# Positions and token bias in the copy of h, and another order of scores, exponentials and value copies

**Profiler page.** The page is one execution under the profiler, slowest core; times in us unless marked ns, Lnnn a source line. Parts: engine busy times, 40 slices in busy tenths (PEclk is TensorE's granted clock), DMA queues, the critical chain, the costliest instruction groups (busy, mean ns, idle before and its releaser), DMA issues.

```text
span 168.0 us, 3349 instructions
## 1 busy us (share of the span) xinstructions
PE 159.6 (95%) x1296; PEld 131.8 (78%) x1296; DVE 88.2 (53%) x182; ACT 84.2 (50%) x135; POOL 63.4 (38%) x42
## 2 busy tenths in 40 slices
PE   6999989899999999999999999999999999999990
PEld 6422457699688698869988898898988989889980
DVE  1000448726446489594355548546545634645474
ACT  3001163746693997353528655266853664539020
POOL 3000002480068009778008805912940870611242
PEclk9999999999996999999999999999999999999999
DMA  5999000005000710080810081053021000000002
GB/s 182 383 420 422 31 4 4 4 4 190 1 0 2 290 42 2 2 326 0 287 45 0 0 274 58 0 193 135 0 99 42 0 0 0 0 2 0 4 23 70
DMA packets 4396, 14.87 MB, mean 88 GB/s; under 512 B 632, under 2 KB 1280, under 8 KB 4384
## 3 DMA queue, kind: packets, MB, share of 16 engines
q1 hardware_dynamic: 4192, 14.56, 23.5%
q10 hardware_dynamic: 192, 0.14, 0.3%
HBM read 14.30 MB, written 0.39 MB: 87 GB/s over the span
## 4 chain that ended last, share of the span: by engine, by line
PE 90%; DVE 4%; issue 2%; ACT 1%; POOL 0%; ACTq 0%; POOLq 0%
PE banks L894 22%; PE banks L901 10%; PE banks L873 7%; PE banks L874 6%; PE banks L883 6%; PE banks L882 6%; PE banks L875 6%; PE banks L704 4%; PE banks L697 4%; PE banks L732 3%; PE banks L768 3%; PE banks L709 2%; PE banks L753 1%; PE banks L802 1%; PE banks L714 1%
## 5 line engine op out<-in xcount | busy, mean ns | idle before, releaser
L894 PE MATMUL banks<-w_s,h_hi 128*128 128x384 f32 x192 | 58.5, 358 | 0.3 <-DVE acc L588 0.3
L568 DVE TENSOR_TENSOR h_lo<-banks,h_hi 128x512 fp32r<-128x512 f32 x48 | 33.0, 690 | 43.4 <-ACT banks L426 43.3
L424 ACT ACTIVATE h_hi<-banks,cols 128x512 fp32r<-128x512 f32 x48 | 33.2, 691 | 40.3 <-PE banks L883 40.2
L901 PE MATMUL banks<-w_s,h_lo 128*128 128x192 f32 x192 | 43.7, 255 | 0.0
L303 POOL TENSOR_TENSOR w_lo<-raw,w_hi 128x768 fp32r<-128x768 f32 x8 | 17.3, 2168 | 53.3 <-DVE w_hi L456 41.8
L894 PEld LDWEIGHTS banks<-w_s,h_hi 128*128 128x128 f32 x192 | 35.8, 188 | 1.8 <-issue 0.7
L901 PEld LDWEIGHTS banks<-w_s,h_lo 128*128 128x128 f32 x192 | 36.1, 190 | 1.2
L426 ACT ACTIVATE banks<-banks,cols 128x512 f32<-128x512 f32 x48 | 31.5, 657 | 0.0
L314 POOL TENSOR_TENSOR w_s<-raw,w_s 128x1152 fp32r<-128x1152 f32 x8 | 21.4, 2673 | 7.3 <-DVE w_s L460 6.7
L873 PE MATMUL banks<-xa_hi,w_hi 128*128 128x512 f32 x48 | 19.9, 415 | 0.2 <-ACT xa_hi L411 0.2
L874 PE MATMUL banks<-xa_hi,w_lo 128*128 128x512 f32 x48 | 19.4, 403 | 0.0
(11 more groups left out here) (116 smaller groups left out, 159.2 us busy)
## 6 DMA issues: line engine op xcount, KB each, us to landing
raw<-in_w_dram SPq DMA_DIRECT2D x8, 768.0 KB, 5.8
raw<-in_w_dram SPq DMA_DIRECT2D x8, 576.0 KB, 3.7
xw_sb<-in_xw_dram SPq DMA_DIRECT2D x6, 352.0 KB, 5.1
wqk<-in_wqk_dram SPq DMA_DIRECT2D x1, 384.0 KB, 7.1
wv<-in_wv_dram SPq DMA_DIRECT2D x1, 384.0 KB, 7.6
out_dram<-y_out SPq DMA_DIRECT2D x4, 96.0 KB, 1.6
wout<-in_wout_dram SPq DMA_DIRECT2D x1, 192.0 KB, 8.9
rows<-in_rows_dram ACTq DMA_DIRECT2D x1, 88.0 KB, 3.0
```

What stands on the lines that cost most here:

```text
L424: nc.scalar.activation(h_hi[par][:, tile, :], src, ACT.Gelu, bias=bias) \
L568: nc.vector.tensor_tensor(h_lo[par][:, t, :], bank[tile_bank(t, par)], h_hi[par][:, t, :].bitcast(F32), ALU.subtract) \
L894: return pe.matmul(bank[4 + wp][:, 0:2 * E], h_hi[par][:, t, tok], w2_s[par][:, t, :, :].rearrange("p a e -> p (a e)"), start=start, stop= ...
L901: pe.matmul(bank[4 + wp][:, 0:E], h_lo[par][:, t, tok], w2_s[par][:, t, 0, :], start=False, stop=False, skip_group_check=True)
```

**Timings so far.**

| what | value |
| --- | --- |
| median of 3 runs | 170.76 us (168.71 to 170.93) |
| the profiled execution's own time | 169.78 us |
| its span | 168.0 us |
| TensorE (PE) busy | 159.6 us, 95% |
| VectorE (DVE), ScalarE (ACT), GpSimd (POOL) busy | 88.2, 84.2, 63.4 us |
| chain that ended last, TensorE's share | 90% |
| the six products for q, k and tails (L732), 16.76 on | 5.42 us |
| the first two score units (L753), 22.10 on | 1.94 us |
| one exponential of a unit (L373) | 0.63 us |
| copy with two operations of 128 x 384 in the expert stage (L630) | 608 ns |

**Reference program.**

```python
h = patchify(x) @ W + b + pos_emb                  # [32 images, 16 patches, 192]
q, k, v = (h @ Wq.T + bq) * SCALING, h @ Wk.T + bk, h @ Wv.T + bv   # 12 heads of 16
attn = softmax(q @ k.T) @ v                        # over images, per patch and head
h = layernorm(h + attn @ Wout.T + bout)
gates = softmax(h @ Wr + br); top_g, top_i = top_k(gates, 2)
for e in range(8):
    out += w_e[:, None] * (gelu(h @ W1[e] + b1[e]) @ W2[e] + b2[e])
return layernorm(h + out)
```

**Modification.** The table `rows`, its load and its product go; positions and token bias lie in `cols` instead, and VectorE adds both while it copies h. ScalarE does the first exponential ahead of the two copies of q_b, and the other two ahead of the copies of the values. TensorE does the first unit of scores ahead of the second half of the tail product, and the first part of the values ahead of the third unit. Six warm matmuls stand before the first layer norm's transposes instead of ten.

```diff
-WARM_NORM = 10
+WARM_NORM = 6
...
-            act.dma_start(rows[:, :], rows_in).then_inc(rows_here, 16)
...
-            act.wait_ge(ha_done, 1)
-            nc.scalar.copy(hT[:, 0, :], bank[0]).then_inc(ha_ready, 1)
...
             nc.scalar.activation(k_b[EB:P, :], bank[0][0:EB, :], ACT.Identity,
                                  bias=col(C_BKB, slice(0, EB))).then_inc(tail_ready, 1)
+            exponentials(0)
             for h in range(2):
                 nc.scalar.activation(q_b[EB:P, :, h, :],
...
-            exponentials(0)
+            exponentials(1)
+            exponentials(2)
             copy_v(0)
-            exponentials(1)
             copy_v(1)
-            exponentials(2)
             copy_v(2)
             copy_v(3)
...
-            dve.wait_ge(hb_done, 1)
-            nc.vector.tensor_copy(hT[:, 1, :], bank[1]).then_inc(hb_ready, 1)
+
+            def embedded(kt, done, ready):
+
+
+                dve.wait_ge(done, 1)
+                nc.vector.scalar_tensor_tensor(
+                    out=hT[:, kt, :].rearrange("p (a i) -> p a i", i=IMGS),
+                    in0=bank[kt].rearrange("p (a i) -> p a i", i=IMGS), scalar=col(C_TOKB + kt),
+                    in1=cols[:, C_POS + PATCHES * kt:C_POS + PATCHES * (kt + 1)].unsqueeze(2)
+                    .broadcast_to([P, PATCHES, IMGS]), op0=ALU.add, op1=ALU.add).then_inc(ready, 1)
+
+            embedded(0, ha_done, ha_ready)
+            embedded(1, hb_done, hb_ready)
...
-                if c + 2 == KC:
-                    pe.wait_ge(rows_here, 16)
-                    positions(bank[0], slice(0, EA))
-                    positions(bank[1][0:EB, :], slice(EA, E))
...
             qk(bank[0], 2, 0)
-            qk(bank[0], 2, 1).then_inc(tail_done, 1)
...
             scores(0)
+            qk(bank[0], 2, 1).then_inc(tail_done, 1)
             scores(1)
+            pe.wait_ge(wv_here, 16)
+            values(0)
             pe.wait_ge(tail_ready, 3)
             pe.wait_ge(ssub, 1)
             scores(2)
-            pe.wait_ge(wv_here, 16)
-            values(0)
             values(1)
```

More of the change, by code:

```diff
@@ L27, with build @@
 C_MASK, C_BVA, C_BVB, C_EPS = 54, 56, 57, 58
[L28 to L34, removed]
+C_ENO, C_BR, C_WR, C_TOKB, C_POS, C_END = 60, 68, 76, 92, 94, 126
+def build(nc, xw, cols_in, wqk_in, wv_in, wout_in, w1, w2, b2, out):
     E = 192
@@ L64, in build @@
         fold = sb("fold", [P, EB])
-        rows = sb("rows", [ROWS, R_END])
         cols = sb("cols", [P, C_END])
@@ L140, in build @@
         xw_in = [sem(f"xw_in{i}") for i in range(KC)]
-        rows_here = sem("rows_here")
         cols_here = sem("cols_here")
@@ L361, in _, with exponentials @@
                 .then_inc(k_ready, 1)
+            def exponentials(u):
+                act.wait_ge(ssub, u + 1)
+                nc.scalar.activation(expd[u][:, :, :].rearrange("p a k -> p (a k)"),
+                                     shifted[u][:, :, :].rearrange("p r c -> p (r c)"), ACT.Exp,
+                                     scale=SCALE).then_inc(sexp, 1)
             act.wait_ge(tail_done, 1)
@@ L369, in _ @@
                                      scale=col(C_MASK + h, slice(EB, P))).then_inc(tail_ready, 1)
[L371 to L375, removed]
             def copy_v(i):
@@ L985, in pack @@
     xw = np.concatenate([xt, tok_w.reshape(-1, P, E)], axis=2)
[L987 to L991, removed]
     head = (np.arange(E) // (E // HEADS)) % 2
@@ L1008, in pack @@
     cols[0:EB, C_WR + experts:C_WR + 2 * experts] = wr[P:E]
+    cols[:, C_TOKB] = tok_b[0:P]
+    cols[0:EB, C_TOKB + 1] = tok_b[P:E]
+    cols[:, C_POS:C_POS + patches] = pos[:, 0:P].T
+    cols[0:EB, C_POS + patches:C_POS + 2 * patches] = pos[:, P:E].T
     def k_tiles(w):
@@ L1022, in pack @@
     w2p = w2.reshape(experts, ht, P, E).transpose(0, 2, 1, 3)
-    return {"xw": xw, "rows": rows, "cols": cols, "wqk": wqk, "wv": wvz, "wout": wo,
+    return {"xw": xw, "cols": cols, "wqk": wqk, "wv": wvz, "wout": wo,
             "w1": w1p, "w2": w2p, "b2": b2}
```

**Predicted.** It took TensorE, busy nearly all the time in the front, to set the end. Gains of 2.0, 0.3 and 0.5 us gave 170.8 - 2.8 = 168.0, put at 167.6 us as other runs of before lie lower; range 165.4 to 169.3.

**Outcome.** The kernel now needs 2.9% less time.

The changed kernel took 165.52 us (median of 4 runs, 165.16 to 167.99) against 170.78 us (168.71 to 170.93); the ratio is 0.9714, with a 95% interval of 0.9636 to 0.9791. The profiled execution took 165.16 us, its span went from 168.0 to 163.4 us. In a later comparison, with more runs of both, the same two kernels took 165.73 and 169.09 us, ratio 0.985 (0.9805 to 0.9895); the effect is therefore better put at 1.0 to 2.0% than at the 3% of the first few runs. The ratios leave out runs over 1.5% above the fastest of the same kernel, of before in the later comparison seven of 18, all of them at a mean granted clock of 0.98 or less, while the medians take in all runs. The granted clock is told as a share: 1.00 is 2.4 GHz, 0.50 is 1.2 GHz.

What follows compares the result with a forecast made beforehand.

Steps and rivals of the forecast that it cites:

- Positions: In the front, four passes on `rows` leave TensorE's chain; VectorE's copy with two additions stays off it; gain 2.0 us.
- Warming: Ahead of the first layer norm, six warm matmuls instead of ten end near 40.7, block nearly there; gain 0.5 us.
- The feared half clock: Less warming drops TensorE to 1.2 GHz; first expert tiles take twice as long, about 172.8 us; slower by over 2%: 0.05.
- Scores: In scores and values, the first unit starts 0.9 us earlier, TensorE waits 0.6 us for q_b; gain 0.3 us (0.1 to 0.5).

**Why the prediction held in its sum and missed a step.**

**The main cause.** The kernel became faster because 2.6 us of TensorE's work left its chain of waits, 2.05 us of the product that added positions and token bias and 0.54 us of warm matmuls, and because the new order kept TensorE's clock up behind the scores, so that this was not lost again. With both savings but the old order the kernel took 168.5 us, ratio 1.0003 to before; with the new order 165.73 us, ratio 0.985, against 169.09 us before beside them. That the order acts through the clock is shown by a kernel with both savings and the old order, in which four warm matmuls fill a wait among the scores: its trace has full clock there, and it took 165.92 us. The new order without the savings took 169.65 us in an earlier comparison, its lowest run 166.70 against 164.91 of the whole change, which says that the savings count as well, though the two did not run side by side.

**Positions: right on the chain, not in the time by itself.** The forecast took 2.0 us off for the product that went and put VectorE's copy with two additions at 0.75 us, off the chain, "by scale" from 608 ns for 384 columns (in proportion that is 0.81). The copy took 0.75 us and ended 0.15 us ahead of the product that reads it (13.43 + 0.75 against 14.33). With the positions moved alone, the products for q started at 14.35 us instead of 16.76, as in the whole change; but the kernel took 168.32 us, ratio 1.0003, as the clock behind the scores took most of it back.

**Warming: right on the chain.** For six warm matmuls instead of ten ahead of the first layer norm the forecast took off 0.5 us. From the first attention product to the first transpose it took 8.61 us instead of 9.15; with six warm matmuls as the only change, 8.60. Behind the six, TensorE waited 0.28 us for the normalised block, which the forecast had nearly there. The feared half clock in the transposes and the first expert tiles, the forecast's way to 172.8 us (its terms, 167.6 and 5.07, give 172.7), came in no trace: the 3.42 us from the first transpose to the first expert product stood in both profiled kernels and in the one with the warming alone.

**Scores: the step that failed.** The forecast gave the new order of scores, tail product, values and exponentials 0.3 us of saved waiting, and nothing for the clock. In time of its own it saved next to nothing: from the first product for q to the first attention product it took 15.43 us against 15.51. TensorE's wait in it went from 0.82 to 0.39 us (the forecast had 0.6), but the pieces take longer apart. The forecast had the first two units, the product between them and the first quarter of the values last some 4.3 us (from 21.2 to 25.5 on its scale); they took 4.69 (18.87 to 23.56). Counted from the start of a piece to the start of the next or to a wait, the products for q, k and tails took 5.60 us against 5.34, the first two units 2.12 against 1.94, the values 5.62 against 5.41; only the third unit, which stops halfway in the trace of before, got shorter, 1.06 against 1.34. What the order was worth was not in the forecast at all. With both savings and the old order, TensorE does 192 thin score matmuls (32 x 32) with a wait of 0.82 us among them (busy 3.25 of 4.20 us), and behind these the granted clock fell to 0.51, the lower of its two levels, 1.2 GHz; the values took 7.09 us instead of 5.41, and the whole stage 17.30 us. The same trace has a second stretch of half clock behind the router's products, where from the first expert product to the first down product it took 13.95 us instead of 12.40; together that is more than the 2.8 us between the two kernels' medians, and the traced execution, at 169.02 us, was the slowest of its ten. Four warm matmuls in that wait, with the old order left, gave 165.92 us instead of 168.5, and the values 5.41 us at full clock. The new order does the same with useful work: the tail product and a quarter of the values stand between the units, and from the first product for q to the end of the values TensorE is busy all but 0.39 us.

The page "TensorE: Matmul & The Clock Gate" of the Trainium skill, in its section on HAM oscillation (HAM is its name for the watch on TensorE's activity), has the clock fall where TensorE waits between bursts of matmuls, in its example for transfers, some 3 to 5 us each time. The traces agree in that filling the wait kept the clock; they differ in that the wait here was only 0.82 us, with matmuls on both sides of it.

**The parts do not add up.** Alone, the positions gave a ratio of 1.0003, the warming 1.0014 and the order 0.9935, and the interval of each holds 1. The kernel before does not always lose clock behind the scores. Its profiled execution had the same wait of 0.82 us, with TensorE busy for 3.20 of 4.10 us, and ran the stage at full clock; its windows over the scores and the values:

```profile
22.10:26.20 4.10, 3.20 (x193) 2.97 (x192) 2.83 (x5) 2.75 (x4) 0.00 (x0) 1.00 0.02 4
26.20:31.70 5.50, 5.42 (x136) 4.06 (x128) 4.73 (x10) 2.51 (x6) 2.49 (x3) 1.00 0.03 6
```

So the wait does not bring the clock down every time. With the positions moved and the old order, all twenty runs, with ten and with six warm matmuls, had a mean granted clock of 0.983 or less, while about half of the 49 runs of before lay at 0.992 to 0.994. Why the fall is so regular with the positions moved is not settled.

**The size.** The forecast was 167.6 us, and 165.52 came, near the lower end of its range. It summed 2.8 us, and the work that left the chain is 2.6; that this came out as time rests on the clock that the new order kept, which the forecast did not have, so the sum is in part luck. In the later comparison the lowest runs differ by 2.45 us (164.91 against 167.36), the medians by 3.4. The first comparison, 5.3 us at the median, holds more than the change: three of its four runs of before lay near 170.8 us, where 49 later runs had medians of 169.56 and 169.09. In the profiled pair 1.5 of the 4.6 us are a stretch of half clock behind the router's 8-column products in the execution of before, which the changed kernel can have too: an execution of it at 168.18 us took 13.65 us for that stage. That the new order alone still had six of ten runs between 169.6 and 170.1 us stays open; a stop of 1.14 us among the attention products, at full clock and with no releaser seen, stands in the trace of the changed kernel at 168.18 us, but no trace shows one in those runs.

**What to carry to other kernels.**

Work taken out of TensorE's chain paid here only where the clock stayed: 2.6 us of it gave nothing with the old order. When a stretch of thin matmuls moves, look at the granted clock of the dense stretch behind it, and at the clock of every run, before summing parts. It was worth trying to fill a wait among thin matmuls, with useful products where the order allowed it or with idle ones: 1.1 us of idle matmuls bought 2.6 us. Where runs of one kernel spread over 2%, a few runs of each are too few to size a gain of 1.5%.

**What was not expected of the hardware.**

Five traces have a wait of 0.82 us among thin matmuls, and in four of them the products behind ran partly at half clock, which cost up to 1.7 us there (7.09 against 5.41 us for the same 128 value matmuls). The fifth, that of the kernel before, kept full clock, and so did the one trace with the wait filled.

The start of the kernel runs at half speed for a time that differs from run to run. In the trace of before the 14 identity matmuls at the start take 0.24 us each, against 0.12 for the same ones ahead of the first layer norm. Behind them, the first four matmul instructions of the embedding, from unchanged code, took 1.72 us in the trace of the new order alone, 1.86 in that of the six warm matmuls alone and 3.04 in that of before, against 1.91 us for four such instructions later. The granted clock of the windows shows nothing of it; here is the kernel before:

```profile
4.90:7.90 3.00, 3.00 (x6) 0.84 (x5) 0.00 (x0) 0.20 (x1) 0.00 (x0) 1.00 1.02 382
7.90:11.80 3.90, 3.90 (x14) 1.04 (x13) 0.00 (x0) 0.00 (x0) 0.00 (x0) 1.00 1.03 419
```

The first window reads 1.00 as the second does, though four such instructions take 3.04 us in the one and 1.91 in the other. The page "TensorE: Matmul & The Clock Gate" of the Trainium skill, in its Part 1, has the watch on TensorE's activity run on its own and not start with the kernel, so that the rise comes at another point in every run. These starts, 1.72 to 3.04 us for the same four instructions, agree.
